# One row tile per turn of the first edge pass by one-hot matmuls instead of a gather

## The diff under test

In slot 2 of each turn the fourth of the four tiles is no longer gathered. Its 128 source numbers are loaded by a broadcast DMA, ScalarE writes them as five shifted rows, VectorE compares these with the node numbers in five instructions (each makes the one-hots of five windows of 125 nodes), TensorE multiplies the 25 one-hots with the pieces in SBUF into one PSUM bank, and ScalarE copies the result to where the gather would have put it. The matmuls are spread over the turn: 5, 10, 5 and 5 windows. The pieces of windows 16 to 24 stay where they were made; those of windows 0 to 15, whose place the pair one-hots overwrite, are loaded again from the table into the buffer of the transposed x, once its products have been read. Counters that both passes share get an offset in the second pass; those lines are left out below.

```diff
@@ -61,6 +61,11 @@
 PIECES = 3 * HID
 MID = N // 2
 PQ = (0, 6, 12, 18, NW)
+PB0 = 2
+BLOCK = 5
+NB = NW // BLOCK
+PQ0 = (0, 1, 2, 3, NB)
+MOVED = 16
 ADDS_AFTER = {3: ((3, 6, 12), (2, 5)), 4: ((2, 6, 9, 12, 13), ())}
 
 
@@ -95,7 +100,7 @@
         ones = sb("ones", [P, P])
         wstart = sb("wstart", [P, NW])
         nodes = sb("nodes", [WIN, NW])
-        middle = sb("middle", [WIN, 1])
+        middle = sb("middle", [WIN, BLOCK])
         srow = sb("srow", [WIN, PT, P], F16)
 
         counts = sb("counts", [P, NI * AB], U8)
@@ -175,7 +180,12 @@
 
         yleft = carve(accb, WIN, NW * PIECES * 2, CH * HID, F32).rearrange("p (j f) -> p j f", j=CH)
 
-        xrdhot = carve(late, P, 2 * T * (KEYS + 1) * 2 + 2 * T * (SB + 1) * 2, T * RD, BF16).rearrange("p (k n) -> p k n", k=T)
+        xmoved = carve(accb, WIN, 0, MOVED * 3 * F, BF16).rearrange("p (w mf) -> p w mf", w=MOVED)
+
+        def pieces_of(w):
+
+            return xmoved[:, w, :] if w < MOVED else xpieces[:, w, :, :].rearrange("p m f -> p (m f)")
+
         xpieces = carve(late, WIN, 0, NW * 3 * F, BF16).rearrange("p (w m f) -> p w m f", w=NW, m=3)
 
         eas = carve(turns, P, 0, SLOTS * T * R, F32).rearrange("p (b r) -> p b r", b=SLOTS)
@@ -201,12 +211,22 @@
         hbuf = carve(shared, P, at, 2 * T * (HID + 1), F32).rearrange("p (a k h) -> p a k h", a=2, k=T)
         onehot = carve(shared, P, at, T * WIN, F32).rearrange("p (k n) -> p k n", k=T)
 
+        at = RELS * F * 4
+        srchot0 = carve(shared, WIN, at, NW * P, BF16).rearrange("p (q n) -> p q n", q=NB)
+        at += NW * P * 2
+        srow0 = carve(shared, WIN, at, BLOCK * P, F16).rearrange("p (o e) -> p o e", o=BLOCK)
+        at += BLOCK * P * 2
+        xrdhot = carve(shared, P, at, T * RD, BF16).rearrange("p (k n) -> p k n", k=T)
+        at += T * RD * 2
+        src0 = carve(shared, WIN, at, GE, I32)
+
         def upper(t):
 
             return t.bitcast(BF16).rearrange("p j (f two) -> p j f two", two=2)[:, :, :, 1]
 
         banks = ps("banks", [P, 8, 512])
         p0, p1, p2, p3 = [banks[:, 2 * n:2 * n + 2, :] for n in range(4)]
+        picked0 = p3[:, 1, 0:3 * F]
         picked = [t[:, 0:PIECES] for t in (p0[:, 0, :], p0[:, 1, :], p3[:, 0, :], p3[:, 1, :])]
         def flat(t):
             return t[:, :, :].rearrange("p a n -> p (a n)")
...
@@ -324,6 +344,8 @@
 
         def by_pool(l, b):
 
+            if l == 0 and b == PB0:
+                return T - 1
             return PK if l == 1 and b == PB else T
 
         def within(column):
...
@@ -381,6 +403,22 @@
                                  ).then_inc(s_xpout, 16)
 
             sp.dma_start(xt[:, :], xt_in).then_inc(s_xt_in, 16)
+
+            def load_sources0(start):
+                for lo, hi in SPLIT:
+                    sp.dma_start(src0[lo:hi, :], src[bass.ds(start, GE)].partition_broadcast(hi - lo)
+                                 ).then_inc(s_src_in, 16)
+
+            sp.wait_ge(s_ranges, 2)
+            load_sources0(PB0 * GE)
+            sp.wait_ge(s_prod_read[0], len(CUTS) - 1)
+            sp.wait_ge(s_xpout, TURN * NC)
+            for lo, hi in SPLIT:
+                sp.dma_start(xmoved[lo:hi, :, :], tables[0].ap()[0:MOVED * WIN, :]
+                             .rearrange("(w p) f -> p w f", p=WIN)[lo:hi, :, :]).then_inc(s_xpout, 16)
+            with sp.Fori(0, NI - 1) as i:
+                sp.wait_ge(s_srow, i + 1)
+                load_sources0(i * (SLOTS * GE) + (SLOTS + PB0) * GE)
 
             for n in range(1, 4):
 
@@ -426,7 +464,8 @@
             pool.memset(eps[:, :], EPS).then_inc(s_const, 1)
             pool.iota(nodes[:, :], pattern=[[WIN, NW]], base=-MID, channel_multiplier=1,
                       allow_small_or_imprecise_dtypes=True).then_inc(s_const, 1)
-            pool.memset(middle[:, :], -float(MID)).then_inc(s_const, 1)
+            pool.iota(middle[:, :], pattern=[[-WIN, BLOCK]], base=BLOCK // 2 * WIN - MID, channel_multiplier=0,
+                      allow_small_or_imprecise_dtypes=True).then_inc(s_const, 1)
 
             def first_remainder(c):
 
...
@@ -584,6 +623,19 @@
                     act.activation(rdhot[:, b % 2, :, :], away[:, :, :], ACT.Relu, bias=ones[:, 0:1], scale=-1.0
                                    ).then_inc(s_rdhot, 1)
 
+                def source_row0(s):
+
+                    act.wait_ge(s_src_in, s * TURN + TURN)
+                    for o in range(BLOCK):
+                        last = act.activation(srow0[:, o, :], src0.rearrange("p (e k) -> p k e", k=T)[:, T - 1, :],
+                                              ACT.Identity, bias=middle[:, o:o + 1])
+                    last.then_inc(s_srow, 1)
+
+                def copy_picked(i):
+
+                    act.wait_ge(s_picked, i * 4 + 4)
+                    to_sbuf(xrows[:, PB0, T - 1, :, :].rearrange("p m f -> p (m f)"), picked0).then_inc(s_pread, 1)
+
                 def iteration(i, more):
 
                     for b in range(SLOTS):
@@ -592,9 +644,14 @@
                         if following:
                             slot_indices(0, ahead[0] * SLOTS + ahead[1], ahead[1])
                             slot_keys(*ahead)
+                        if b == PB0 - 1:
+                            copy_picked(i)
                         relation_sums(i, b)
                         if following:
                             relation_onehots(*ahead)
+                        if b == 0 and more:
+                            act.wait_ge(s_shot, i * NB + NB)
+                            source_row0(i + 1)
 
                 act.wait_ge(s_idx_in[2], 16)
                 for b in range(AHEAD):
@@ -603,6 +660,7 @@
                 for b in range(AHEAD):
                     slot_keys(0, b)
                     relation_onehots(0, b)
+                source_row0(0)
                 with act.Fori(0, NI - 1) as i:
                     iteration(i, True)
                 iteration(NI - 1, False)
...
@@ -838,7 +897,24 @@
                     relation_products(p3[:, 0, 0:SLOTS * VW],
                                       lambda r: relsums[:, r, :, :].rearrange("p b d -> p (b d)")).then_inc(s_wsum, 1)
 
-                def group(i, b, before_rows=None):
+                def pick_rows(s, q):
+
+                    if q == 0:
+                        pe.wait_ge(s_pread, s + 1)
+                    pe.wait_ge(s_shot, s * NB + PQ0[q + 1])
+                    for w in range(PQ0[q] * BLOCK, PQ0[q + 1] * BLOCK):
+                        last = pe.matmul(picked0, srchot0[:, w // BLOCK, w % BLOCK * P:(w % BLOCK + 1) * P],
+                                         pieces_of(w), start=(w == 0), stop=(w == NW - 1))
+                    last.then_inc(s_picked, 1)
+
+                def pick_ahead(i, b, more):
+
+                    if b < PB0:
+                        pick_rows(i, b + 4 - PB0)
+                    elif more:
+                        pick_rows(i + 1, b - PB0)
+
+                def group(i, b, before_rows=None, picks=True, more=True):
                     g, par = i * SLOTS + b, b % 2
                     visits = load_packed(pe, g) // PACK
 
@@ -847,8 +923,12 @@
                     count_pairs(par)
                     if before_rows is not None:
                         products(before_rows)
-
-                    pe.wait_ge(s_rows[0][b], i * (16 * T) + 16 * T)
+                    if picks:
+                        pick_ahead(i, b, more)
+
+                    pe.wait_ge(s_rows[0][b], i * (16 * by_pool(0, b)) + 16 * by_pool(0, b))
+                    if b == PB0:
+                        pe.wait_ge(s_pread, i + 2)
                     pe.wait_ge(s_zread, i * SLOTS + (b + 1))
                     pe.wait_ge(s_rdhot, i * (SLOTS * (T + 1)) + (b + 1) * (T + 1))
                     sum_rows(p2[:, par, 0:RD], b, rdhot[:, par, :, :]).then_inc(s_visit[0], 1)
@@ -859,10 +939,12 @@
                             pe.reg_add(beyond, beyond, 1)
                             pe.wait_ge(s_xhot[0], pe.snap(extra))
                             count_pairs(par)
-                            sum_rows(p3[:, 1, 0:RD], b, xrdhot).then_inc(s_xvisit[0], 1)
+                            sum_rows(p3[:, 0, SLOTS * VW:SLOTS * VW + RD], b, xrdhot).then_inc(s_xvisit[0], 1)
                             pe.wait_ge(s_xz, pe.snap(beyond))
-                            relation_products(p3[:, 1, RD:RD + VW], lambda r: xsums[:, r * VW:(r + 1) * VW]
+                            relation_products(p3[:, 0, SLOTS * VW + RD:SLOTS * VW + RD + VW], lambda r: xsums[:, r * VW:(r + 1) * VW]
                                               ).then_inc(s_xw, 1)
+                            pe.reg_add(summed, summed, XSUMS[0])
+                            pe.wait_ge(s_xadded[0], pe.snap(summed))
 
                 pe.wait_ge(s_w_in, 16 * 13)
                 pe.wait_ge(s_xt_in, 16)
@@ -872,13 +954,16 @@
                         pe.wait_ge(s_prod_read[0], n + 1 - len(self_banks))
```

(55 more changed lines are left out.)

## What the kernel has to compute

```python
hr = jnp.einsum('nd,rdo->rno', x, weight)          # 8 relations, 128 x 128 each
msg = hr[edge_type, src]
agg = jax.ops.segment_sum(msg, dst, num_segments=3125)
out = jax.nn.relu(agg + x @ self_loop_weight + bias)
...
x = _layernorm(x + out, axis=-1)
```

## Baseline

| | us |
|---|---|
| median of the times | 2252.86 |
| the profiled execution's own time | 2255.86 |
| its span in the profile | 2254.0 |
| first edge pass, 60 to 1020 us: span, TensorE busy, VectorE busy | 960.0, 659.8, 541.5 |
| the same: ScalarE busy, GpSimd busy | 544.8, 731.3 |
| second edge pass, 1100 to 1870 us: span, TensorE busy, GpSimd busy | 770.0, 731.2, 572.2 |

### One profiled run, no edit

One profiled execution on the slowest core, in us unless ns is written; L12 is line 12 of the kernel. 1 busy time (PEld: TensorE's weight loads), 2 busy tenths in 40 slices (PEclk: granted clock), 3 DMA queues, 4 the chain that ended last, 5 costly groups with the idle time before them and its releaser, 6 DMA issues.

```text
span 2254.0 us, 50380 instructions
## 1 busy us (share of the span) xinstructions
PE 1732.3 (77%) x13240; PEld 1433.6 (64%) x13241; DVE 1541.1 (68%) x3941; ACT 959.3 (43%) x2267; POOL 1433.1 (64%) x1453
## 2 busy tenths in 40 slices
PE   3666666666766667666799999999999995298597
PEld 2555455554555455545688888888888884276486
DVE  8555555555555555555688888888888887655457
ACT  6555555555555555553122222222222223353262
POOL 6777777777777777774677777777777761300011
PEclk9888888888788888886799999999999995599798
DMA  5222222222222222221233333333333320000000
GB/s 187 78 77 76 77 77 79 75 79 77 75 79 76 77 77 75 79 77 40 44 66 62 68 68 62 67 68 63 67 68 64 67 55 12 18 6 11 12 6 23
DMA packets 203706, 141.54 MB, mean 63 GB/s; under 512 B 128981, under 2 KB 180345, under 8 KB 203547
## 3 DMA queue, kind: packets, MB, share of 16 engines
q0 software_dynamic: 56448, 101.24, 18.8%
q1 hardware_dynamic: 146683, 38.33, 7.6%
q10 hardware_dynamic: 544, 1.61, 0.2%
HBM read 132.81 MB, written 8.25 MB: 63 GB/s over the span
## 4 chain that ended last, share of the span: by engine, by line
POOL 35%; issue 28%; PE 16%; DVE 11%; DMA 4%; ACT 4%; DVEq 1%; POOLq 1%; ACTq 0%; PEldq 0%; PEld 0%
POOL turns L458 17%; POOL early L458 17%; PE banks L968 7%; DMA early<-table_x,idx 4%; PE banks L825 4%; ACT turns L581 2%; PE banks L831 2%; PE banks L817 1%; PE banks L916 1%; PE banks L1028 1%; DVE shared L1236 1%; DVE shared L1225 1%; DVE shared L1224 1%; DVE small L1223 1%; DVE small L1226 1%
## 5 line engine op out<-in xcount | busy, mean ns | idle before, releaser
L458 POOL DMA_INDIRECT early<-table_x,idx x784 | 764.8, 976 | 248.4 <-issue 231.0
L458 POOL DMA_INDIRECT turns<-table_msg,idx x588 | 574.9, 978 | 183.7 <-issue 180.9
L825 PE MATMUL banks<-turns,early 128*128 128x200 bf16 x2352 | 290.9, 285 | 263.1 <-DMA early<-table_x,idx 263.0
L825 PEld LDWEIGHTS banks<-turns,early 128*128 128x128 bf16 x2352 | 229.2, 111 | 322.6 <-DMA early<-table_x,idx 314.2
L916 PE MATMUL banks<-acc,late 125*128 125x240 bf16 x3528 | 388.5, 267 | 31.4 <-DVE turns L1441 31.4
L916 PEld LDWEIGHTS banks<-acc,late 125*128 125x128 bf16 x3528 | 339.8, 99 | 53.7 <-issue 36.8
L1328 DVE TENSOR_TENSOR counts<-counts,banks 125x625 f32 x196 | 157.8, 805 | 292.6 <-PE banks L825 292.4
L817 PE MATMUL banks<-late 128*125 128x500 bf16 x784 | 310.0, 473 | 49.0 <-DVE late L1311 22.9
L1308 DVE TENSOR_SCALAR late<-iota,turns 128x626 bf16<-128x626 f16 x784 | 261.0, 396 | 113.5 <-issue 61.0
L581 ACT ACTIVATE turns<-iota,turns 128x200 bf16<-128x200 f16 x784 | 294.7, 449 | 0.1
L1434 DVE TENSOR_SCALAR late<-srow,nodes 125x512 bf16<-125x512 f16 x882 | 271.9, 376 | 33.1 <-issue 28.8
(11 more groups left out here) (178 smaller groups left out, 2369.3 us busy)
## 6 DMA issues: line engine op xcount, KB each, us to landing
early<-table_x,idx POOLq DMA_INDIRECT x784
turns<-in_ea_t SPq DMA_DIRECT2D x196, 64.0 KB
turns<-in_src SPq DMA_DIRECT2D x49, 224.0 KB
turns<-table_msg,idx POOLq DMA_INDIRECT x588
table_x<-late SPq DMA_DIRECT2D x5, 420.0 KB
x<-in_x_windows SPq DMA_DIRECT2D x5, 320.0 KB, 7.3
acc<-in_x_t SPq DMA_DIRECT2D x1, 1562.5 KB, 8.3
table_att<-shared SPq DMA_DIRECT2D x5, 288.8 KB
```

Of the source, the lines that this page charges most:

```text
L458: pool.indirect_dma_start(rows[:, b, k, 0:TABW[l]] if l > 0 else xrows[:, b, k, :, :].rearrange("p m f -> p (m f)"), None, tables[l].ap(), ...
L825: last = pe.matmul(to, xrows[:, b, k, m, :], kinds[:, k, :], start=(k == 0 and m == 0), stop=(k == T - 1 and m == 2))
```

## Expected

The prediction took GpSimd's gathers, one each 1.28 us, to bound the first edge pass. From 2253 us it took 63 for gathers saved, added 3 for slowed gathers and 9 for the start: 2202 us, between 2188 and 2226 in 8 of 10.

## On the chip

Faster: a run takes 2.3% less time than it did.

| | before | after |
|---|---|---|
| median of four executions, us | 2253.74 (2252.76 to 2254.90) | 2202.19 (2197.77 to 2203.70) |
| ratio | | 0.9768, 95% interval 0.9751 to 0.9785 |
| span of the profiled execution, us | 2254.0 | 2200.4 |
| last gather of the first pass issued at, us | 1032.8 | 983.3 |
| first gather of the second pass at | 1097.3 | 1047.2 |

The change takes 51.6 us off; the forecast was 2202 us. The table says where: 49.5 us are gained by the last gather of the first pass, 50.1 by the first of the second; the second pass is 3.7 us shorter, and the rest is the same to 0.2 us (400.3 and 400.5 us). Together (50.1, 3.7 and -0.2) they are the 53.6 us between the two profiled executions; the profiled one of before, 2255.86 us, was 2.1 us above its median.

The account below looks back on a forecast made before the run.

Parts of the forecast that it names:

- The gather is worth 1.28 us a turn, 63 us in 49 turns: First edge pass, GpSimd: one gather fewer in each of 49 turns takes 63 us off, at 1.28 us each.
- The added work slows the gathers by some 3 us over the pass: First edge pass: added VectorE and ScalarE work may slow gathers or their indices a little, 3 us over the pass.
- ScalarE's part: First edge pass, each turn: five short instructions and a copy added on ScalarE, perhaps 1.5 us, with room for them.
- TensorE nearly fills the new turn, but fits: First edge pass: TensorE's 14 us a turn plus 5 to 6 us comes near the new 19.2 us turn, expected to fit.
- a sign of half clock: First edge pass: 500-column matmuls average 479 ns, far over their full-clock time, cited for TensorE taking over the pace.
- The clock moved the way I argued: First edge pass: granted clock 0.8, expected to suffice because it is 0.9 or more where TensorE is busy nine tenths.
- The start loses 9 us once: Start of first pass: loading the moved pieces (8.3 us) and fifteen matmuls before TensorE's second group stall 9 us once.
- The other side: First edge pass: TensorE at half clock sets the pace, 22.8 us a turn, ending about 2366 us; chance of slower 0.06.

## Review

### Why the prediction was right

The main cause of the outcome: the first edge pass runs at the pace of GpSimd's gathers, 1.28 us from one to the next, and the change issues one of sixteen fewer per turn. With that gather left out and nothing put in its place the kernel took 2194.1 us, 59.3 us less than the kernel before beside it, at the old clock of 0.84. With the gather kept and all the new work added it took 2269.9 us, 12.2 us more than the kernel before on the same chip, at a clock of 0.95 to 0.98. Point by point:

- **The gather is worth 1.28 us a turn, 63 us in 49 turns.** Right for 48 of the 49 turns, which took 60.1 us less. The forty-ninth gains nothing: in turn 0 GpSimd waits for indices, and without that gather turn 1 still began at 52.3 us instead of 52.0. The Trainium skill, "Perfetto Trace Analysis", section "DMA Instruction — SWDGE (GPSIMD)", says that the profiled span of such a DMA ends when the last descriptor has been written, not when the data has moved. The trace agrees: a gather's span is 0.95 us, the next starts 0.30 us after it, and in the chain of waits of the kernel before the rows came 2.62 us after a gather began. The size of the rows doesn't show in the pace either: the second pass gathers rows of 320 bytes where the first gathers 768, with the same median span, 944 against 946 ns, and the same 1.25 us from start to start where gathers follow back to back. So what is saved is, by all that the traces show, a step in GpSimd's issuing and not the moving of rows; no run changed the row size alone.
- **The added work slows the gathers by some 3 us over the pass.** Oversized by 1.7 us: the step went from 1.2787 to 1.2805 us, 1.3 us over the pass. ScalarE's part was undersized, at 1.5 us a turn: five rows take 2.2 us and the copy 0.47. It had the room, busy 407.6 of 560 us in the steady stretch.
- **TensorE nearly fills the new turn, but fits.** It fits with more room than said. I put it near 19.2 us; it needed 15.8. The matmuls cost 0.163 us each (0.18 was forecast), and the work that was there already became cheaper: the granted clock of the first pass rose from 0.84 to 1.00, and the 500-column matmul fell from 479 to 387 ns. The prediction took the 479 ns as a sign of half clock, but at a clock of 1.00 it is still 387 ns, though the matmul behind starts 0.21 us later: matmuls overlap, and only 92 of the 479 ns went with the clock. The clock moved the way I argued, and by itself it bought no time: at 0.84, without the new matmuls, the gain was 59 us all the same. Whether the room needed it is open. No run held the clock at 0.84 with the new matmuls; 14.1 us a turn before plus 4.1/0.84 gives an estimate of 19.0 us, just under the turn of 19.2.
- **The start loses 9 us once.** 10.6 us. The load of the moved pieces took 10.55 us, not 8.3; gathers and loads of source numbers ran beside it, and no run shows which of them slowed it. I had given the load nearly the whole loss, and that step was wrong in its parts: with the load left out the gathers gained back only 5.5 us. The rest stays with the source rows, the onehots and the thirty one-hot matmuls that TensorE does ahead of its third group's sums, the first fifteen of them partly at half clock.
- **The other side: TensorE at half clock takes over, 2366 us.** It did not happen in the pass. In the first pass of the kernel after half clock showed only at the start: after TensorE had stood 7.69 us for the load, its first fifteen one-hot matmuls took 3.94 us instead of 2.4. TensorE can take over: with each new matmul issued twice the turn was 19.83 us and the kernel 2240.6 us, and that at a clock of 1.00, not at half of it.

That the sum (2253 less 63, plus 3 and 9, is 2202 us) met 2202.19 is in part luck, because small misses cancel. Up to the last gather of the first pass the sum had said 50.7 us less (62.7 - 12) and the trace shows 49.5: 1.3 us less for the gather of turn 0, 1.6 less for the start, 1.7 more for the gathers that were hardly slowed. The second pass came out 3.7 us shorter, 752.7 us from its first gather to its last against 756.4. The kernel with only the gather left out, which has the second pass of before, took 753.9 us for it, and the kernels made from the change took 752.7 to 755.1. So about 2.5 us differ between executions of the same second pass, and the 3.7 us aren't put down to the change; what they come from stays open.

### What to carry to other kernels

When one engine issues work at a fixed step and is hardly made to wait, taking one item off it gains that step. The work that replaces it was nearly free here, because each engine's own sum per turn stayed under the new turn; compute that sum for TensorE at the clock it will have when busier, not at the one it has now. Here one tile moved over left TensorE about 3.4 us of room; a second tile's matmuls (4.1 us) would bring TensorE to about 19.8 us a turn while fourteen gathers need 17.9, an estimate from the runs by which it would be 0.6 us a turn slower than one tile. And charge the first turn by itself: data that must be moved before the first use, and everything queued behind it on an in-order engine, cost 10.6 us here, a sixth of the gain.

### What the runs showed of the hardware

- With matmuls added to a stretch with waits the older matmuls of that stretch became faster: the granted clock went from 0.84 to 1.00 and the whole of TensorE's work with the 25 extra matmuls was 15.8 us a turn, against 14.1 before (659.8 of 960 us, in turns of 20.5). 4.1 us of new work cost 1.7 us of busy time.
- The clock fell to 0.50 in the start of the kernel after, while TensorE stood 7.69 us for a load, and its next fifteen matmuls of 384 columns took 3.94 us. At 1.00 twenty of them take 3.25 us.
- An indirect gather of 128 rows kept GpSimd 0.95 us, with 0.30 us to the next, for rows of 768 and of 320 bytes alike (median spans 946 and 944 ns).
- With the same added matmuls and a sixteenth gather the clock was 0.95 in the first stretch and 0.98 in the second; with fifteen gathers it was 1.00. These are the clocks of whole stretches; no run here took apart when it fell within a turn.
- The step of the gathers was 1.279 to 1.281 us in the executions of three kernels and 1.285 to 1.286 in those of two others that shared a chip, where the kernel before also took 2257.7 us instead of 2253.4. Times of different chips are compared by ratio.
